# Normalising the second chunk during the first output stage, with early turned tiles, and a new order inside the attention unit

**Profiler page.** How to read it: one execution, slowest core, us unless ns; L and a number is a source line. 1 busy time by engine, 2 the same in 40 slices (tenths; PEclk the granted TensorE clock), 3 DMA queues, 4 the chain that set the end, 5 groups by cost and what they waited for, 6 DMA issues and landing times.

```text
span 3164.3 us, 57333 instructions; the slowest of 8 cores (3143.0 to 3164.3 us)
## 1 busy us (share of the span) xinstructions
PE 2911.9 (92%) x20256; PEld 1593.6 (50%) x20256; DVE 1615.2 (51%) x2295; ACT 1474.1 (47%) x2082; POOL 120.8 (4%) x227
## 2 busy tenths in 40 slices
PE   2999999999979999996999999999999997999999
PEld 1545555555544444443556556666555664444444
DVE  2535656565530000014469998999989995000000
ACT  2436666666630000002358888888888885000000
POOL 0000000000010100000000000000000001010000
PEclk8999999999989999997889999999999999999999
DMA  9433333332286677667313222222222217567762
GB/s 230 110 50 66 54 66 57 62 65 53 53 168 140 135 153 151 127 116 188 80 31 50 36 43 43 35 50 36 47 39 37 48 23 147 127 133 152 155 128 72
DMA packets 160338, 281.29 MB, mean 89 GB/s; under 512 B 89008, under 2 KB 97200, under 8 KB 148656
## 3 DMA queue, kind: packets, MB, share of 16 engines
q0 software_dynamic: 39568, 155.37, 31.1%
q1 hardware_dynamic: 102064, 88.70, 10.9%
q10 hardware_dynamic: 18432, 33.56, 2.8%
HBM read 379.46 MB, written 34.08 MB: 131 GB/s over the span
## 4 chain that ended last, share of the span: by engine, by line
PE 80%; issue 7%; ACT 6%; DMA 3%; DVE 3%; another core or an unknown queue 1%; ACTq 0%; POOL 0%; DVEq 0%; SPq 0%; POOLq 0%
PE PS L384 31%; PE PS L287 23%; PE PS L264 7%; PE PS L275 7%; PE PS L353 5%; ACT PP L603 4%; PE PS L331 3%; PE PS L321 2%; DMA QC<-awt 1%; DVE S L483 1%; DVE cols L490 1%; PE PS L300 1%; ACT QC L574 1%; DVE stats L405 1%
## 5 line engine op out<-in xcount | busy, mean ns | idle before, releaser
L287 PE MATMUL PS<-xnT,wqsb 128*128 128x512 bf16 x4096 | 1011.4, 381 | 31.5 <-ACT QC L574 29.0
L384 PE MATMUL PS<-xnT,QC 128*128 128x512 bf16 x4096 | 910.7, 379 | 17.4 <-DMA QC<-cst 9.0
L483 DVE SCALAR_TENSOR_TENSOR S<-basesb,PS 128x1024 f32<-128x1024 f32 (+7 forms) x768 | 677.4, 906 | 315.3 <-PE PS L353 314.7
L490 DVE TENSOR_REDUCE cols<-S 128x1 f32<-128x128 f32 (+15 forms) x512 | 658.6, 1286 | 31.3 <-issue 3.2
L611 ACT ACTIVATE PP<-S,cols 128x128 bf16<-128x128 f32 (+15 forms) x512 | 618.7, 1208 | 86.3 <-DVE cols L490 84.2
L384 PEld LDWEIGHTS PS<-xnT,QC 128*128 128x128 bf16 x4096 | 399.6, 98 | 502.0 <-issue 25.3
L287 PEld LDWEIGHTS PS<-xnT,wqsb 128*128 128x128 bf16 x4096 | 375.7, 98 | 418.7 <-issue 79.7
L603 ACT COPY PP<-PS 128x1024 bf16<-128x1024 bf16 (+7 forms) x768 | 557.5, 763 | 0.6 <-PE PS L275 0.2
L503 DVE TENSOR_TENSOR S<-PS,S 128x512 f32<-128x512 f32 x128 | 88.4, 692 | 903.0 <-PE PS L384 870.3
L264 PE MATMUL PS<-V,PP 128*128 128x129 bf16 x4352 | 331.9, 221 | 97.6 <-ACT PP L603 96.2
L264 PEld LDWEIGHTS PS<-V,PP 128*128 128x128 bf16 x4352 | 273.0, 98 | 225.5 <-issue 181.4
(11 more groups left out here) (53 smaller groups left out, 632.1 us busy)
## 6 DMA issues: line engine op xcount, KB each, us to landing
xnT<-wo POOLq DMA_DIRECT2D x144, 512.0 KB, 22.5
wqsb<-wq POOLq DMA_DIRECT2D x64, 1024.0 KB, 10.1
S<-x SPq DMA_DIRECT2D x128, 256.0 KB, 4.9
out<-S ACTq DMA_DIRECT2D x128, 256.0 KB, 4.4
PP<-x SPq DMA_DIRECT2D x8, 2048.0 KB, 14.8
S<-x SPq DMA_DIRECT2D x8, 2048.0 KB, 10.7
QC<-awt POOLq DMA_DIRECT2D x8, 1024.0 KB, 42.2
QC<-wkv POOLq DMA_DIRECT2D x4, 1024.0 KB, 23.6
```

The lines of the kernel that those rows point to most:

```text
L287: mm = E.matmul(bank(6).rearrange("p (t n) -> p t n", t=4), wqs[:, h % 2, k, :], xnT[:, tt * 4:(tt + 1) * 4, k, :], start=(k == 0), stop=( ...
L384: mm = E.matmul(bank(g % 4), lhs, wo_r[:, gi % WOS, i % 4, :], start=(i == 0), stop=(i == KO - 1))
L483: E.scalar_tensor_tensor(s_ring(c, s)[:, ka:kz], base[:, S - q0 + ka:S - q0 + kz], SLOPES[h], slot(part % 2)[:, 0:kz - ka], ALU.mult, ALU. ...
L490: E.tensor_reduce(c_nm[s % 4], s_ring(c, s)[:, 0:parts[-1][1]], axis=AX.X, op=ALU.max, negate=True).then_inc(v_m, 1)
```

**Starting point.**

| what | value |
|---|---|
| median of three runs | 3147.79 us |
| profiled execution / span of its slowest core | 3165.84 / 3164.3 us |
| TensorE (PE) busy | 2911.9 us, 92% of the span |
| VectorE (DVE) / ScalarE (ACT) busy | 1615.2 us (51%) / 1474.1 us (47%) |
| chain that ended last, TensorE's share | 80% |
| line 287, query matmuls, x4096 | busy 1011.4 us |
| line 384, output matmuls, x4096 | busy 910.7 us |
| line 503, VectorE's addition of x, x128 | busy 88.4 us, idle before them 903.0 us |

**Computes.**

```python
xn = _layernorm(x, axis=-1)                      # x: (8, 2048, 4096) f32
q = (xn @ Wq).reshape(b, s, 32, 128)
k, v = split(xn @ Wkv)                           # one key and value head of 128
scores = jnp.einsum('bqhd,bkd->bhqk', q, k) * 128 ** -0.5 + slopes * (kpos - qpos)   # causal
attn = jax.nn.softmax(scores, axis=-1)
att = jnp.einsum('bhqk,bkd->bqhd', attn, v).reshape(b, s, h) @ Wo
gate = softmax of the top 16 of 64 router scores # (xn @ Wq_w.T) @ keys.T
z = (xn @ A_w.T).reshape(..., 64, 8) * gate[..., None]
out = x + att + (z.reshape(..., 512) @ B_w.T) * 2
```

**Change tried.** The second chunk's x tiles are loaded, measured and scaled in the first half of the first chunk's output stage, one tile per four blocks; seven of the eight normalised tiles go to a buffer in memory (`dxn`) and are read back later, the eighth stays. Three tiles are turned between blocks of the last column strip of that stage, into parts of `xnT` that `wo` no longer needs, for which the second chunk's tiles get another order. The output stage's PSUM ring has three banks in place of four, to leave banks for these transposes. The router weights are read back one block earlier. In the token stage the `awt` matmuls of a tile come two tiles later; at the start of the kernel the `wkv` and `awt` loads wait for the first x tiles and `base` comes last. In an attention unit TensorE's queries come ahead of values and transposes, ScalarE copies the transposed probabilities before it scales the unit's result, and VectorE takes the maximum before the reciprocal. At the end of the attention stage the last units' transposes and values stand at other places between the first output matmuls, and the waits for the last results come later.

```diff
+AL = 2
+ORDER = [list(range(8)), [4, 5, 6, 0, 1, 2, 3, 7]]
+EARLY = 3
+LNO = [1, 2, 3, 4, 5, 6, 7, 0]
+KSEQ = list(range(28)) + list(range(H, H + 4)) + list(range(28, H))
+OB = [6, 0, 1]
...
+    dxn = nc.dram_tensor("xn", [NT, 128, D], BF16, kind="Internal").ap()
...
+    xn_out = [wq_f[:, 0:4096], wq_f[:, 4096:8192]]
+    xn_in = [wq_f[:, 4096:8192], PP_f[:, 0:4096], PP_f[:, 4096:8192]]
...
+        if c == 0:
+            return xn[i % 2], a_xn, i + 1
+        if i == 0:
+            return xn_in[0], a_xn, 2 * NT
+        return xn_in[i % 3], l_xn[i % 3], 16 * (i // 3 + (i % 3 > 0))
...
+            def load_xn(i):
+                if i >= EARLY:
+                    E.wait_ge(p_x, 4 * (NT + i - EARLY + 1))
+                E.wait_ge(st_xn[(i - 1) % 2], 16 * ((i - 1) // 2 + 1))
+                E.dma_start(out=xn_in[i % 3], in_=dxn[i]).then_inc(l_xn[i % 3], 16)
...
-                E.dma_start(out=base[:], in_=dbase).then_inc(l_base, 16)
...
                 E.dma_start(out=dwr, in_=wrt).then_inc(st_wr, 16)
-            else:
-                E.wait_ge(st_wr, 16)
-                E.wait_ge(p_o, 64)
-                E.dma_start(out=wrt, in_=dwr).then_inc(l_wr, 16)
-                for i in range(4):
-                    E.wait_ge(st_o[i], 16 * 16)
-                E.dma_start(out=xb[1], in_=dx[(n0 + 1) * 128:(n0 + 2) * 128, :]).then_inc(l_x[1], 16)
...
+                if c == 0 and i + 2 == NT:
+                    E.dma_start(out=base[:], in_=dbase).then_inc(l_base, 16)
+                if c and EARLY <= i < NT:
+                    load_xn(i)
...
+            def load_x(k):
+                r0 = (NT + ORDER[1][LNO[k]]) * 128
+                E.dma_start(out=xb[0], in_=dx[r0:r0 + 128, :]).then_inc(l_x[0], 16)
             if c + 1 < NC:
-                E.dma_start(out=xb[0], in_=dx[(n0 + 8) * 128:(n0 + 9) * 128, :]).then_inc(l_x[0], 16)
+                load_x(0)
...
+                    if c + 1 < NC and t in (3, 7) and 1 <= 2 * f + t // 7 <= NT:
+                        k = 2 * f + t // 7
+                        E.wait_ge(a_xn, NT + k)
+                        if k < NT:
+                            E.dma_start(out=dxn[LNO[k - 1]], in_=xn_out[(k - 1) % 2]).then_inc(st_xn[(k - 1) % 2], 16)
+                            load_x(k)
+                        else:
+                            load_xn(1)
+                            load_xn(2)
...
+            if c + 1 < NC:
+                E.wait_ge(st_wr, 16)
+                E.wait_ge(p_o, 63)
+                E.dma_start(out=wrt, in_=dwr).then_inc(l_wr, 16)
...
+                if i == 0:
+                    if c:
+                        E.wait_ge(p_o, c * 64 - 5)
+                    else:
+                        E.wait_ge(l_x[0], 16)
                 E.dma_start(out=kvr[:, i * 16:(i + 1) * 16, 0:256], in_=dwkv[:, i * 16:(i + 1) * 16, :]).then_inc(l_kv[i], 16)
...
+                if i == 0:
+                    if c:
+                        E.wait_ge(p_o, c * 64 - 1)
+                    else:
+                        E.wait_ge(l_x[1], 16)
                 E.dma_start(out=aw[:, i * 8:(i + 1) * 8, :], in_=dawt[:, i * 8:(i + 1) * 8, :]).then_inc(l_aw[i], 16)
...
                 E.wait_ge(v_wr, 4)
+                token_transposes(0, 0)
             else:
                 E.wait_ge(v_o, 64 * c)
...
+                E.wait_ge(v_wr, 5)
+            for i in range(NT + AL):
+                n = c * NT + i
+                if i < NT:
+                    E.wait_ge(a_x, 2 * n + 2)
+                    E.wait_ge(v_x, 2 * n + 2)
...
+                if i + 1 < NT and (c == 0 or i + 1 >= EARLY):
+                    token_transposes(c, i + 1)
+                if i >= AL:
+                    n -= AL
+                    if n >= 2:
...
+            E.wait_ge(v_z, (c + 1) * NT - 1)
+            query_matmuls(c, 0, 72)
             E.wait_ge(v_z, (c + 1) * NT)
-            query_matmuls(c, 0, 72)
...
+                query_matmuls(c, (76 if c else 72) + 8 * s, 80 + 8 * s)
                 if s >= LAG[c]:
                     values(c, s - LAG[c])
                 if s >= LT:
                     transposes(c, s - LT)
-                query_matmuls(c, (76 if c else 72) + 8 * s, 80 + 8 * s)
...
-            E.wait_ge(v_b, PART[(c, UN)])
             for i in range(2):
-                E.wait_ge(t_c[i], 16 * (c * 32 + 31))
+                E.wait_ge(t_c[i], 16 * (c * 32 + 28))
                 E.wait_ge(t_z[i], 16 * 4 * (c + 1))
-            order = list(range(H - 1)) + [H, H + 1, H + 2, H + 3, H - 1]
...
-                    if g >= 4:
-                        E.wait_ge(v_o, g - 3)
+                    if g % 64 == 1:
+                        E.wait_ge(v_b, PART[(c, UN)])
+                    if g >= 3:
+                        E.wait_ge(v_o, g - 2)
...
+                        if f == 0 and t == 0 and i == 5:
+                            values(c, UN - 3)
+                        if f == 0 and t == 0 and i == 12:
+                            transposes(c, UN - 2)
+                        if f == 0 and t == 0 and i == 26:
+                            values(c, UN - 2)
+                        if f == 0 and t == 0 and i == 32:
+                            transposes(c, UN - 1)
+                        if f == 0 and t == 1 and i == 8:
+                            values(c, UN - 1)
+                        if f == 0 and t == 0 and i == KO - 4:
+                            for b in range(2):
+                                E.wait_ge(t_c[b], 16 * (c * 32 + 31))
...
-                        k = order[i]
+                        k = KSEQ[i]
...
-                        mm = E.matmul(bank(g % 4), lhs, wo_r[:, gi % WOS, i % 4, :],
+                        mm = E.matmul(bank(OB[g % 64 % 3]), lhs, wo_r[:, gi % WOS, i % 4, :],
...
+                    if c + 1 < NC and f == 7 and 2 <= t < 2 + EARLY:
+                        token_transposes(c + 1, t - 2)
...
+            E.wait_ge(l_x[b], 16 * (i // 2 + 1 if c == 0 else 4 + i + 1))
...
+                moments(0, 0)
+            for i in range(NT + AL + 1):
+                if i < NT and (c == 0 or i >= EARLY):
+                    tokens_out(c, i)
+                if c == 0 and i + 1 < NT:
+                    moments(0, i + 1)
+                if i >= AL + 1:
+                    gating(c, i - AL - 1)
...
-                    if s >= LAG[c]:
-                        one_over_sum(c, s - LAG[c])
...
                                     negate=True).then_inc(v_m, 1)
-                elif s >= LAG[c]:
+                if s >= LAG[c]:
                     one_over_sum(c, s - LAG[c])
...
-                if c + 1 < NC and f == 7:
-                    moments(c + 1, 0)
...
+                    if c + 1 < NC and f < 4 and t in (2, 6):
+                        moments(c + 1, 2 * f + t // 6)
+                    if c + 1 < NC and f == 7 and t == 7:
+                        E.wait_ge(l_wr, 16)
+                        E.tensor_copy(kvr[:, :, 256:320], wrt).then_inc(v_wr, 1)
                     E.wait_ge(p_o, g + 1)
                     E.wait_ge(l_r[g % 4], 16 * (g // 4 + 1))
                     if g >= 4:
                         E.wait_ge(st_o[g % 4], 16 * (g // 4))
-                    E.tensor_add(ost[:, g % 4, :], bank(g % 4), xr[:, g % 4, :]).then_inc(v_o, 1)
+                    E.tensor_add(ost[:, g % 4, :], bank(OB[g % 64 % 3]), xr[:, g % 4, :]).then_inc(v_o, 1)
+                    if c + 1 < NC and f == 7 and 2 <= t < 2 + EARLY:
+                        tokens_out(c + 1, t - 2)
...
-            if c and t == 0:
+            if c and i < 2:
                 E.wait_ge(p_q, 64 * c)
-            if c and t == 1:
-                E.wait_ge(p_o, 64 * c)
-            if t >= 2:
-                E.wait_ge(p_x, 4 * (n - 1))
-            E.activation(xn[b], xb[n % 2], AF.Identity, bias=ln[:, 3:4],
+            if c and i >= 2:
+                E.wait_ge(st_xn[b], 16 * (i // 2))
+            if c == 0 and i >= 2:
+                E.wait_ge(p_x, 4 * (i - 1))
+            E.activation(xn_out[b] if c else xn[b], xb[0 if c else b], AF.Identity, bias=ln[:, 3:4],
                          scale=ln[:, 2:3]).then_inc(a_xn, 1)
...
-                if s >= LAG[c]:
-                    out_value(s - LAG[c])
...
                         E.copy(pt_ring(c, u)[:, ka // 128:kz // 128, :],
                                tp(part)[:, 0:kz - ka].rearrange("p (j n) -> p j n", n=128)).then_inc(a_t, 1)
+                if s >= LAG[c]:
+                    out_value(s - LAG[c])
...
-                if c + 1 < NC and f == 7:
-                    normalise(c + 1, 0)
...
+                    if c + 1 < NC and f < 4 and t in (2, 6):
+                        normalise(c + 1, 2 * f + t // 6)
                     E.wait_ge(v_o, g + 1)
                     E.dma_start(out=dout[r0:r0 + 128, f * 512:(f + 1) * 512], in_=ost[:, g % 4, :]).then_inc(st_o[g % 4], 16)
+                    if c + 1 < NC and f == 7 and 2 <= t < 2 + EARLY:
+                        tokens_out(c + 1, t - 2)
```

(160 more changed lines are left out.)

14 lines of the change are left out of this document (3 added, 11 removed).

**Forecast.** TensorE was taken to bound the kernel, its idle time lying at stage borders, the start and short attention waits. The terms, minus 26, 5, 48, 10 and 10, plus 13, sum to minus 86: 3062 us, range 3015 to 3112.

**Effect.** Run time went down by 2.9%.

The changed kernel took 0.9706 of the time before, 95% interval 0.9671 to 0.9741: two runs of 3045.51 and 3071.47 us stand against four of 3147.61 to 3149.84 us. Executions in which the cores of a die were longer at a lower granted clock (of the four here, those of 3166.09 and 3543.44 us) are left out of all times and ratios, and stages are read from a core without it: core 7 here, span 3041.3 us at a mean clock of 0.987, before 3144.9 us at 0.985.

What follows compares the result with a forecast made beforehand.

Steps and rivals of the forecast that it cites:

- The attention term: Attention loop: half of the 96.2 us that values wait for ScalarE's copies should go, minus 48 us.
- The first reason: Attention loop: eight 512-column query matmuls now stand between, covering values' waits for copies, 0.7 us each; part of minus 48.
- The second: Attention loop: ScalarE's copy no longer queues behind the division, so values wait less; part of minus 48 us.
- VectorE's maximum before the reciprocal: Second chunk's attention: the maximum now precedes the reciprocal, which gives some of the gain back; no size given.
- The second chunk's start: TensorE's 34.3 us of stops there shrink: minus 26 us, and about 5 more for a clock that falls less.
- the low-rank weights: Second chunk's start: some 8 of 34.3 us of stops stay, since these weights still land late.
- Start: Kernel start: 22.5 us of waits for low-rank weights, half hidden by two more tiles' work, minus 10 us.
- Drain: End of chunk one's attention: 6.6 and 9.6 us idle in two 20 us stretches, mixed clock; minus 10 us.
- the cost in the output stage: Output stage: tile moments in VectorE's queue, and transfers of x and normalised tiles adding DMA load; plus 13 us.
- The feared way to slower: Output stage: late x tiles hold VectorE's evictions past three banks, 14 us for each of eight tiles, 3174 us; slower 0.04.

**Why the prediction was right, and where its reasons were not.**

**Direction and size.** Forecast were 3062 us and a gain of 86; core 7, from which the stretches below are read, gained 104 us (3144.9 to 3041.3), and the ratio of the runs is 0.9706 (0.9671 to 0.9741). The main cause is the order inside the attention unit: put into the kernel before by itself it gave 75 us (3075.1 us, ratio 0.9765), and taken out of the changed kernel it left 3123.17 us. That the sum came near is partly luck, because its errors offset each other: attention gave 80 us where 48 were forecast, while the first chunk's drain and output stage lost 19 where a net of 3 was forecast, and the end of the kernel lost 4, for which there was no term.

**The attention term was under-sized, and neither of its reasons was the cause.** The prediction took half of the 96 us that the values waited for ScalarE's copies, since eight query matmuls would now stand in between and the copy would no longer queue behind the division. Measured, from a chunk's first score matmul to its last queries (its loop): first chunk 678.2 to 618.3 us, second 1009.5 to 989.7, together 80 instead of 48. The first reason misreads the order: queries stood between a unit's transposes and the next values before, too, as the first rows below show (L275, 1.89 us of L287, L264). The second does not decide: with queries first and ScalarE reading the query bank ahead of the scaling, the copy still behind it, the runs took 3045 to 3068 us.

**What held the values back was ScalarE's read of the queries.** In every fourth unit a group of queries is complete and ScalarE reads it out (L574 before, L635 after). With the queries last this read waited for them, and the copy of the transposed probabilities (L603) stood behind it in ScalarE's order; with the queries first they are finished in time. One such unit of the kernel before and one of the changed kernel, each on its slowest core (start, length, engine, line, operation; in brackets idle, releaser):

```profile
403.24 0.22 PE L275 MATMUL PS<-identsb,PP 128*128 128x128 bf16 x1
...
403.30 1.89 PE L287 MATMUL PS<-xnT,wqsb 128*128 128x512 bf16 x8
...
405.28 0.60 ACT L574 ACTIVATE QC<-PS 128x512 bf16<-128x512 f32 x1 [1.07 <-PE PS L287]
...
405.78 0.26 ACT L603 COPY PP<-PS 128x128 bf16<-128x128 bf16 x1
...
406.18 0.22 PE L264 MATMUL PS<-V,PP 128*128 128x129 bf16 x1 [0.78 <-ACT PP L603]
```

```profile
400.96 0.60 ACT L635 ACTIVATE QC<-PS 128x512 bf16<-128x512 f32 x1 [0.16 <-PE PS L331]
...
401.15 0.22 PE L319 MATMUL PS<-identsb,PP 128*128 128x128 bf16 x1
...
401.52 0.27 ACT L662 COPY PP<-PS 128x128 bf16<-128x128 bf16 x1
...
403.43 0.22 PE L308 MATMUL PS<-V,PP 128*128 128x129 bf16 x1
```

In the first chunk's loop of the kernel before (core 7), TensorE's values and ScalarE's read waited equally often and almost equally long (us in total, times, longest):

```profile
PE PS L264 <- ACT PP L603: 53.8, 61, 1.0
...
ACT QC L574 <- PE PS L287: 53.0, 61, 2.1
```

Each of the 61 waits of the values ends 0.9 to 1.3 us after one of the 61 reads begins. In the changed kernel's loop TensorE waits 0.6 us in all. In the second chunk's loop 21.5 us of values' waits for copies and 25.8 us of queries' waits for the read became 31.1 us of values' waits for the scaling. No run kept the queries last and moved the read alone behind the copy, so for the kernel before this is read from its trace.

**The step that was missed is a buffer of which there is one.** The queries of a head gather in a single PSUM bank, and ScalarE must read it before the next ones start. Moving the queries ahead of the values is not enough: alone, with ScalarE and VectorE in their old order, it left 3121 us, against 3123 with the whole order old. ScalarE then stood first, in the scaling, for the reciprocal of values that came after the queries, and TensorE waited 119.8 us in 126 times for the read behind it. With the read ahead of the scaling the wait was 31.9 us, and the first chunk's loop went from 674.9 to 618.6 us. A wait for this read was on the page before, 29.0 us of query matmuls, and the prediction did not ask what moving the queries would do to it. The Trainium skill, "PSUM — Partial Sum Buffer", section "Engine vs sequencer instructions", says that ScalarE's queue is strictly first in, first out. The trace agrees: the read began at 392.54 us, in the order of the program, after a scaling that had stood 1.11 us for VectorE's reciprocal, while the queries had ended at 391.4 us.

**The mirror image.** With queries last, ScalarE's and VectorE's new order made the kernel slower, 3192 to 3196 us against 3123. The read of the queries is then at the head of ScalarE's order, ahead of both the copy and the scaling: in the first chunk's loop ScalarE stood 131.4 us in 61 waits for queries, and over the whole span the values waited 160.2 us in 226 times for the scaling, which reads their own single bank and comes behind both.

**VectorE's maximum before the reciprocal** was expected to give something back in the second chunk. It did not show: with the reciprocal first again, that loop took 994.4 us instead of 989.7.

**The second chunk's start was right.** Expected were 31 us; from the last output block to the first score matmul 34.4 were measured (167.9 to 133.5), and the same 133.6 with the unit order put back. TensorE's idle time in this stretch fell from 43.1 to 17.1 us, the 26 that were forecast; its two long stops fell from 13.6 and 21.0 to 1.6 and 13.9 us. The other 8.4 us are less busy time, of which three tiles' turning (5.4 us) only moved into the output stage. The stop that stays was put down to the low-rank weights; it is the fourth tile's read from memory, which SyncE issues only after the first tile's keys, at 1371 us, and which is awaited until 1392 us at a DMA share of 0.92 to 1.01. The clock still falls there, to 0.66 between 1380 and 1400 us, a mix of both levels, during TensorE's stop of 13.9 us, and is back at 1.00 (2.4 GHz) in the next hundred; before it was 0.62 between 1420 and 1460 us. The Trainium skill, "TensorE: Matmul & The Clock Gate", section "HAM oscillation — how this bites in real kernels", describes this fall when TensorE waits for transfers; the rows agree.

**Start: right.** 10 us were forecast, 12.7 came (199.9 to 187.2 us); the 22.5 us of waits for the low-rank weights are gone, and about half came back, as was forecast, in longer waits for normalised and turned tiles (22.4 to 33.5 us).

**Drain: wrong; the cost in the output stage was there.** From the first chunk's last queries to its last output block the prediction had 10 us less drain and 13 us of cost, a net of 3; measured are 19.2 more on core 7, 15 to 24 on four cores. Turning three tiles takes 5.4 of the 19.2 (three blocks of 9.6 instead of 7.8 us). One wait for `wo` takes 4.9, and the 32 matmuls behind it 8.7 us instead of 7.1. Some 6.5 lie in the drain: the second output block ends 58.4 us after the last queries began, against 51.9 before. There the values wait 18.4 us for the scaling instead of 6.8 for copies, and ScalarE stood 7.58 us for a transfer that turns results, 8.97 before, at a DMA share of 1.05. With the unit order alone put back the stretch stayed long (549 to 555 us on four cores) for another reason: on three of them the drain was no longer than before (the second block ended after 50.3 to 51.0 us), but TensorE then stood 3.8 to 7.4 us for an eviction (VectorE's reading of a finished output bank). What lengthens the drain with the new order and the rest of the change together (54 us with the new order alone) was not separated.

**The feared way to slower is real but small.** VectorE stood 41.3 us in six waits for x tiles, 11.9 at the longest. On core 7 the three banks hid all of it; on three other cores of the same run TensorE stood 1.0 to 2.5 us for an eviction, and with the unit order put back once 7.4 us. That eviction was held by its own 256 KB block of x, issued right behind a 2 MB x tile: VectorE stood 20.0 us for it. The forecast for this case was 14 us for each of eight tiles.

**What to carry to other kernels.**

When work is moved on one engine to fill a wait, list every buffer that it writes and of which there is only one, and look where its reader stands in the other engine's queue: the move pays only when the reader does not stand behind something that now comes later. Here the queries' move was worth 2 us by itself (3121 against 3123) and 55 to 78 once ScalarE read the query bank ahead of the scaling (3045 to 3068); ScalarE's and VectorE's new orders without it cost 70. So test such moves together and apart, and don't drop one because it shows nothing by itself.

**What was not expected of the hardware.**

The small transfers that turn the results landed late while the queues were full: with 16 loads of `wo` under way (DMA share 1.05 to 1.07) ScalarE stood 7.58 and 2.24 us for them in the changed kernel, and 8.97 us in the kernel before. The extra x and normalised tiles took the DMA share of the output stage from 0.65 to 0.78 and TensorE's busy time there from 436.46 to 433.45 of 440 us: nearly free, once past the first blocks.
